# f32 weights cast on ScalarE and VectorE, and the second pass's first norm and two thirds of gate and up moved into the last attention periods

**Profiler page.** One profiled execution on the slowest core, in us unless ns is written; L12 is line 12 of the kernel. 1 busy time (PEld: TensorE's weight loads), 2 busy tenths in 40 slices (PEclk: granted clock), 3 DMA queues, 4 the chain that ended last, 5 costly groups with the idle time before them and its releaser, 6 DMA issues.

```text
span 1707.6 us, 25917 instructions; the slowest of 8 cores (1689.4 to 1707.6 us)
## 1 busy us (share of the span) xinstructions
PE 1522.8 (89%) x8800; PEld 731.4 (43%) x8800; DVE 696.1 (41%) x1092; ACT 580.4 (34%) x1171; POOL 286.5 (17%) x511
## 2 busy tenths in 40 slices
PE   0487898988989872999999999999999999999997
PEld 0243444444444440444444444444444444444443
DVE  1664777767767641223214224214223223223212
ACT  1264767667676651211112112111111211211111
POOL 1112343343434343001001001001001001001000
PEclk9998999999999996899999999999999999999999
DMA  9464577677774777501201201202102202102101
GB/s 154 101 105 116 151 172 138 181 148 158 189 131 148 154 226 275 197 1 62 87 1 62 87 1 67 83 1 75 74 1 74 75 1 75 74 1 75 50 1 62
DMA packets 114429, 163.53 MB, mean 96 GB/s; under 512 B 71997, under 2 KB 73021, under 8 KB 113598
## 3 DMA queue, kind: packets, MB, share of 16 engines
q1 hardware_dynamic: 105022, 120.45, 22.4%
q0 software_dynamic: 9280, 41.42, 13.9%
HBM read 144.55 MB, written 60.82 MB: 120 GB/s over the span
## 4 chain that ended last, share of the span: by engine, by line
PE 72%; SPq 7%; DMA 6%; DVE 6%; issue 4%; POOL 3%; ACT 1%; DVEq 0%; POOLq 0%; ACTq 0%
PE ps L698 20%; PE ps L709 19%; PE ps L684 19%; SPq L291 4%; DMA arena<-x 4%; PE ps L553 3%; PE ps L586 2%; DMA v_d<-arena 2%; SPq L332 1%; DVE stat L860 1%; DVE stat L861 1%; PE ps L529 1%; PE ps L569 1%; POOL arena L429 1%; PE ps L666 1%
## 5 line engine op out<-in xcount | busy, mean ns | idle before, releaser
L698 PE MATMUL ps<-arena 128*128 128x512 bf16 x1536 | 364.5, 380 | 1.0 <-DVE arena L988 1.0
L709 PE MATMUL ps<-arena 128*128 128x512 bf16 x1536 | 363.3, 379 | 0.0
L684 PE MATMUL ps<-arena 128*128 128x512 bf16 x1536 | 336.3, 379 | 0.0
L1015 DVE SCALAR_TENSOR_TENSOR arena<-ps,arena 128x512 bf16<-128x512 f32 x192 | 132.7, 691 | 498.1 <-PE ps L709 498.1
L843 ACT ACTIVATE arena<-ps 128x512 bf16<-128x512 f32 x192 | 114.4, 596 | 505.8 <-PE ps L698 505.8
L403 POOL TENSOR_SCALAR stat<-stat 128x1 f32<-128x1 f32 x128 | 29.6, 231 | 1307.3 <-DVE stat L864 1305.3
L698 PEld LDWEIGHTS ps<-arena 128*128 128x128 bf16 x1536 | 150.5, 98 | 183.2 <-issue 3.0
L709 PEld LDWEIGHTS ps<-arena 128*128 128x128 bf16 x1536 | 150.4, 98 | 181.9 <-issue 1.1
L684 PEld LDWEIGHTS ps<-arena 128*128 128x128 bf16 x1536 | 149.4, 98 | 176.3
L788 ACT ACTIVATE arena<-ps,ngmax 128x128 bf16<-128x128 f32 x512 | 145.5, 368 | 61.2 <-DVE ngmax L925 61.2
L553 PE MATMUL ps<-arena 128*128 128x512 bf16 x512 | 127.7, 396 | 21.9 <-ACT arena L750 21.2
(11 more groups left out here) (67 smaller groups left out, 1394.2 us busy)
## 6 DMA issues: line engine op xcount, KB each, us to landing
arena<-x SPq DMA_DIRECT2D x64, 512.0 KB, 5.5
arena<-x_d SPq DMA_DIRECT2D x64, 512.0 KB, 5.0
x_d<-arena POOLq DMA_DIRECT2D x32, 512.0 KB, 4.9
y<-arena SPq DMA_DIRECT2D x32, 512.0 KB, 2.7
v_d<-arena SPq DMA_DIRECT2D x16, 512.0 KB, 7.1
arena<-v_d SPq DMA_DIRECT2D x256, 32.0 KB
arena<-wg_b SPq DMA_DIRECT2D x3, 2048.0 KB, 21.6
arena<-wu_b SPq DMA_DIRECT2D x3, 2048.0 KB, 24.8
```

Of the source, the lines that this page charges most:

```text
L684: mm = e.matmul(ps[:, b, :], hb[:, k, s * 128:(s + 1) * 128], wd[:, k, half * 512:(half + 1) * 512], start=(k == 0), stop=(k == 23))
L698: mm = e.matmul(ps[:, m % 2, :], wg[:, k, m * 128:(m + 1) * 128], xT2[:, k, :], start=(k == 0), stop=(k == 7))
L709: mm = e.matmul(ps[:, 2 + m % 2, :], wu[:, k, m * 128:(m + 1) * 128], xT2[:, k, :], start=(k == 0), stop=(k == 7))
L1015: e.scalar_tensor_tensor(hb[:, m, :], ps[:, 2 + m % 2, :], QSCALE, hb[:, m, :], ALU.mult, ALU.mult).then_inc(v_h, 1)
```

**Old kernel.**

- median of 3 runs: 1706.67 us (1703.85 to 1707.28)
- the profiled execution: 1709.19 us, span 1707.6 us on the slowest core
- TensorE matmul busy: 1522.8 us (89%)
- VectorE, ScalarE, GpSimd busy: 696.1, 580.4, 286.5 us
- share of the chain that ended last: PE 72%, SyncE's queue 7%, DMA 6%, DVE 6%, issue 4%, POOL 3%

**Computes.**

```python
# x: (4, 8192, 1024) f32; w_gate, w_up: (3072, 1024) int32; w_down: (1024, 3072) int32
def attn(x, Wq, bq, Wdown, bdown, Wup, bup, Wout, bout):
    q = x @ Wq + bq
    kv = (x @ Wdown + bdown) @ Wup + bup          # latent of 256
    q = q.reshape(B, T, 16, 64)
    k, v = jnp.split(kv.reshape(B, T, 16, 128), 2, axis=-1)
    ...                                           # (rope is computed by the reference's helper)
    att = softmax(jnp.einsum('bthd,btgd->bthg', q, k) / 8)   # heads against heads, per token
    return jnp.einsum('bthg,btgd->bthd', att, v).reshape(B, T, D) @ Wout + bout
def ffn(x, w_gate, w_up, w_down):                 # each weight times 1/127
    h = silu(x @ wg.T) * (x @ wu.T)
    return h @ wd.T
x = x + layernorm(attn(layernorm(x)))
x = x + layernorm(ffn(layernorm(x)))
```

**Modification.** The attention weights come over SyncE's queue as f32, into buffers that are not yet in use, and ScalarE and VectorE write the bf16 copies. Only the output projection's weight still comes through GpSimd's casting queue, once the query weight has landed. The first period has its own order of pieces (latent, keys, values 0 to 3, queries). The arena is laid out anew, so that the second pass's input, norm and two thirds of gate and up lie where the last attention periods no longer need the space. Tile 0's norm of the second pass takes the place of a first-pass norm in the period before the last and is done inside it and the last one; its transposes stand between the last turn and attend, and the last two output projections stand behind the first gate group. In the second pass the norm of the next tile moves among the gate and up groups, with four norm buffers instead of two.

```diff
-for _nm, _b in (("wq", 16384), ("wdn", 4096), ("wk", 4096), ("xT", 8192), ("xln", 8192), ("xin", 8192),
-                ("qp0", 16384), ("kk0", 16384), ("wv", 4096), ("lat", 2048), ("vtm", 8192), ("bv", 2048),
-                ("aoT", 8192), ("wo", 16384), ("xm", 8192), ("xr", 12288), ("bo", 4096),
-                ("qp1", 16384), ("kk1", 16384), ("vz", 16512), ("P", 4096), ("PT", 4096), ("rz", 4096)):
+for _nm, _b in (("wq", 16384), ("wdn", 4096), ("wk", 4096), ("xT", 8192), ("wv", 4096), ("lat", 2048), ("vtm", 8192),
+                ("bv", 2048), ("xln", 8192), ("xin", 8192), ("qp0", 16384), ("kk0", 16384), ("qp1", 16384),
+                ("kk1", 16384), ("rz", 4096), ("vz", 16512), ("P", 4096), ("PT", 4096),
+                ("aoT", 8192), ("wo", 16384), ("xm", 8192), ("xr", 12288), ("bo", 4096)):
...
+SB2["xi"] = SB1["xin"]
+SB2["xln2"] = SB1["xln"]
+SB2["xT2"] = (SB1["kk1"][0], 8192)
...
+            if T == -1:
+                if part == 0:
+                    return
+                if s == 0:
+                    xp(0, 2)
+                    xp(0, 3)
+                elif s == 1:
+                    lat(0, 0)
+                    lat(0, 1)
+                elif s <= 5:
+                    keys(0, 2 * s - 4)
+                    keys(0, 2 * s - 3)
+                elif s == 6:
+                    for i in range(4):
+                        values(0, i)
+                elif s <= 14:
+                    queries(0, s - 7)
...
             load_xin(0, 0)
+            e.dma_start(c_bias, cb_bias).then_inc(s_const, 16)
             load_xin(0, 1)
+            e.dma_start(c_ident, cb_ident).then_inc(s_const, 16)
+            e.dma_start(wdn_f, wdn_r.rearrange("(k p) n -> p k n", p=128)).then_inc(s_wdn, 16)
...
+            e.dma_start(wk_f, wk_r.rearrange("(k p) n -> p k n", p=128)).then_inc(s_wk, 16)
...
+            e.dma_start(wv_f, wv_r.rearrange("(k p) n -> p k n", p=128)).then_inc(s_wv, 16)
+            for i in range(4):
+                if i == 2:
+                    load_xin(1, 0)
+                    load_xin(1, 1)
+                e.dma_start(wq_f[:, 2 * i:2 * i + 2, :],
+                            wq_r.rearrange("(k p) n -> p k n", p=128)[:, 2 * i:2 * i + 2, :]).then_inc(s_wqf[i], 16)
...
             for T in range(-1, TILES):
+                if T == TILES - 1:
+                    e.wait_ge(p_q, 8 * TILES)
+                    for i in range(NCAST):
+                        e.wait_ge(s_cast[i], 48)
+                    load_wg(0)
+                    load_wg(1)
                 if T >= 0:
                     turn_v(T, 1)
                     load_xr(T, 0)
+                if T == TILES - 1:
+                    e.wait_ge(p_s, NQ * (TILES - 1))
+                    load_wu(0)
+                    load_wu(1)
+                    e.wait_ge(p_v, 8 * TILES)
+                    e.wait_ge(v_v, 4 * TILES)
+                    e.wait_ge(s_vs, 32 * TILES)
+                    load_wg(2)
                 if T + 2 < TILES:
                     load_xin(T + 2, 2)
                     load_xin(T + 2, 3)
+                elif T + 2 == TILES:
+                    load_xi(0, 2)
+                    load_xi(0, 3)
...
+                elif T + 3 == TILES:
+                    load_xi(0, 0)
+                    load_xi(0, 1)
...
             e.wait_ge(p_s, NQ * TILES)
-            for s in range(SUB):
-                load_xi(0, s)
+            load_wu(2)
+            load_xi(1, 0)
+            load_xi(1, 1)
...
-            for s in range(SUB):
-                xp2(0, s)
+            wout(TILES - 1, 5)
+            turn(NO * TILES - 1)
+            xp2(0, 0)
+            xp2(0, 1)
+            attend(NO * TILES - 1)
+            xp2(0, 2)
+            xp2(0, 3)
...
                     mm.then_inc(p_g, 1)
+                    if u == 0 and m == 0:
+                        wout(TILES - 1, 6)
+                        wout(TILES - 1, 7)
...
+            e.wait_ge(s_wdn, 16)
+            e.copy(wdn, wdn_f).then_inc(a_wdn, 1)
...
+                if T == -1 and s in (4, 7):
+                    for k in (0, 2) if s == 4 else (4, 6):
+                        e.wait_ge(s_wqf[k // 2], 16)
+                        e.copy(wq[:, k, :], wq_f[:, k, :]).then_inc(a_wq, 1)
...
+                if T == -1 and s in (4, 7):
+                    for k in (1, 3) if s == 4 else (5, 7):
+                        e.wait_ge(s_wqf[k // 2], 16)
+                        e.tensor_copy(wq[:, k, :], wq_f[:, k, :]).then_inc(v_wq, 1)
```

More of the change, by code:

```diff
@@ L152, in build_program @@
         s_const = sem("const")
-        s_bvo = sem("bvo")
-        s_wdn, s_wk, s_wq, s_wv, s_wo = (sem("load_" + n) for n in ("wdn", "wk", "wq", "wv", "wo"))
+        s_bvo, s_mask = sem("bvo"), [sem("mask%d" % i) for i in range(2)]
+        s_wqf = [sem("wq_f%d" % i) for i in range(4)]
+        s_wdn, s_wk, s_wv, s_wo = (sem("load_" + n) for n in ("wdn", "wk", "wv", "wo"))
         s_cast = [sem("cast%d" % i) for i in range(NCAST)]
@@ L178, in build_program @@
         a_bq, a_xln, a_lat, a_k, a_q, a_v = (sem("a_" + n) for n in ("bq", "xln", "lat", "k", "q", "v"))
+        a_wdn, a_wk, a_wv, a_wq, v_wq = (sem(n) for n in ("a_wdn", "a_wk", "a_wv", "a_wq", "v_wq"))
         a_exp, a_lnz, a_rz, a_wo = (sem("a_" + n) for n in ("exp", "lnz", "rz", "wo"))
@@ L189, in build_program, with ring_bank @@
         B_S, B_T, B_O, B_Z, B_RING = 0, 2, 3, 4, 5
-        def ring_bank(name):
-            return B_RING + RING.index(name) % 3
+        def ring_bank(kind, i, t):
+            first = t == 0 and (kind in ("lat", "k", "q") or (kind, i // 2) == ("xp", 1) or (kind, i // 4) == ("v", 0))
+            first = first or (t == 1 and (kind, i // 2) == ("xp", 0))
+            return B_RING + (RING_FIRST if first else RING).index("%s%d" % (kind, i)) % 3
         def dense(T, s, part, xp, lat, keys, queries, values, wout):
-            if part == 0:
+            if T == -1:
[15 more added lines that the diff above has]
+                    queries(0, s - 7)
+                else:
+                    xp(1, 0)
+                    xp(1, 1)
+            elif part == 0:
                 if s == 0:
@@ L259, in sp_program @@
         def sp_program(e):
[L260 to L266, removed]
             def load_xin(t, s):
@@ L291, in turn_v, with load_wg, load_wu, load_xi @@
                     e.dma_start(dst, src).then_inc(s_vz, 16)
+            def load_wg(i):
+                e.dma_start(wg[:, i, :, :], wg_b.rearrange("(k p) n -> p k n", p=128)[:, :, i * 1024:(i + 1) * 1024]
+                            ).then_inc(s_wg[i], 16)
+            def load_wu(i):
+                e.dma_start(wu[:, i, :, :], wu_b.rearrange("(k p) n -> p k n", p=128)[:, :, i * 1024:(i + 1) * 1024]
+                            ).then_inc(s_wu[i], 16)
+            def load_xi(u, s):
+                n = 4 * u + s
+                e.wait_ge(s_x1[n % 3], 16 * (n // 3 + 1))
+                if n >= 2:
+                    e.wait_ge(a_xn2, n - 1)
+                else:
+                    e.wait_ge(a_xln, 4 * TILES)
+                e.dma_start(xi[:, n % 2, :], x1_d[x_rows(u, s), :]).then_inc(s_xi[n % 2], 16)
             def load_xr(t, s):
@@ L318, in sp_program @@
                     turn_v(T + 1, 0)
[L319 to L334, removed]
                 if T >= 0:
@@ L377, in sp_program @@
                 if u + 1 < TILES:
-                    for s in range(SUB):
-                        load_xi(u + 1, s)
+                    load_xi(u + 1, 2)
+                    load_xi(u + 1, 3)
+                if u + 2 < TILES:
+                    load_xi(u + 2, 0)
+                    load_xi(u + 2, 1)
                 store_y(u, 0)
@@ L435, in ln1 @@
                     root(LN1, s, v_var1, 4 * t + s + 1, g_nb1)
+                elif t == TILES:
+                    root(LN2, s, v_var2, s + 1, g_nb2)
             for s in range(SUB):
                 ln1(0, s)
+            e.wait_ge(s_wqf[3], 16)
+            e.dma_start(wo, wo_r.rearrange("(k p) n -> p k n", p=128)).then_inc(s_wo, 16)
             for T in range(-1, TILES):
@@ L455, in gp_program @@
             add_x1(TILES - 1, 3)
-            for s in range(SUB):
-                root(LN2, s, v_var2, s + 1, g_nb2)
             for u in range(TILES):
[L459 to L467, removed]
+                if u + 1 < TILES:
+                    for s in range(SUB):
+                        root(LN2, s, v_var2, 4 * (u + 1) + s + 1, g_nb2)
+                for s in range(SUB):
                     root(LN3, s, v_var3, 4 * u + s + 1, g_nb3)
@@ L504, in free_ring @@
             def free_ring(name, T):
-                n = len(RING) * T + RING.index(name) - 3
-                while n >= -2 * len(RING) and not wait_read(RING[n % len(RING)], n // len(RING)):
+                order = RING_FIRST if T == -1 else RING
+                n = order.index(name) - 3
+                while T >= -2:
+                    if n < 0:
+                        T -= 1
```

(119 more changed lines are left out.)

100 lines of the change are left out of this document (42 added, 58 removed).

**Predicted.** With TensorE back to back in the second pass, only two places where it starves, start and transition, could gain: 1706.7 - 31 - 40 = 1636 us, plus a little for the last period, 1638; 8 times in 10 between 1622 and 1658.

**Outcome.** The edit saved 2.7% of the run time.

The changed kernel took 1661.6 us (median; 1659.8 to 1663.7) against 1706.9 us, a ratio of 0.973 with a 95% interval of 0.9716 to 0.9744: 45 us, or 2.7%, faster. The prediction had 1638 us and a range that ended at 1658. The profiled execution took 1663.65 us, with a span of 1662.1 us on its slowest core, core 5.

A forecast was written before the change was run, and what follows sets the result against it.

The forecast's parts named there:

- TensorE is back to back in the second pass, and what is won ahead of it is won at the end.: Second pass, from 689 us on: TensorE is never idle, so nothing changes inside and each microsecond won earlier counts fully.
- The transition gives 40 us: Last attend step to first gate group: 689.3 - 641.1 less some 8 us for transposes and output projections, 40 us won.
- The start gives 31 us: Before the first scores: input and latent weight loaded first bring them from 99.6 to near 68 us, 31 us earlier.
- this sum: Start: loads in by about 48 us, a few microseconds of casting, some 16 for eight query groups; first scores near 68.
- The periods that follow keep their length.: Attention periods between the first scores and the transition: claimed to stay as long as before.
- the 2 us set aside: Last attention period: a little added, 2 us, for four weight loads SyncE issues before a residual row and the values' last turn.
- The way to the other side.: Strongest case for a slower kernel: slow plain loads plus a held values' turn, ending at 1722 us; slower had chance 0.02.
- Plain f32 loads at half the rate: Start, part of the slower case: plain f32 loads run at half the rate, so first scores come at 115 us.
- The held values' turn: Last period, part of the slower case: four early weight loads delay the values' turn by as much as the transition gives.

**Why the kernel is faster, and why the prediction missed.**

**The main cause.** The 45 us are the gap between the last attend step and the first gate group, which shrank from 47.7 to 2.9 us on core 5, the slowest core after; the other changes nearly cancel (start 19.9 us less, attention tiles 17.7 more, second pass 2.5 more). In the kernel before, tile 0's second-pass norm stood behind the last residual rows and adds in the order of SyncE and GpSimd, so that TensorE idled through a chain of transfer, adds, roots, scaling and transposes. Its longest wait there, core 7 before, ends with the norm's scaling on ScalarE (L825):

```profile
675.97 1.01 PE L666 MATMUL ps<-c_ident,arena 128*128 128x128 bf16 x8 [25.40 <-ACT arena L825]
```

With the norm alone put back there, and the weights still loaded early, the gap was 36.0 us in the mean of 8 cores (47.6 before, 3.0 after) and the kernel took 1688.8 us instead of 1661.6. So the norm's place is worth 33.0 us of the gap and 27 us of the time. The other 11.6 us of the gap went with the norm still in its old place, where the early weight loads let the last residual rows land sooner, but in that run tile 7 was 7.9 us longer than in the kernel before. So the second gain, the 20 us before the first scores, was nearly eaten by the attention tiles behind them (11.6 us of growth in the mean).

**TensorE is back to back in the second pass, and what is won ahead of it is won at the end.** Right. The second pass went from 1018.1 to 1020.6 us on core 5, with two output projections of 4.3 us moved into it.

**The transition gives 40 us, as the weights and tile 0's norm are ready before the last attend.** Right in mechanism and nearly in size: 44.8 us of gap less 2.5 in the second pass, 42.3 us.

**The start gives 31 us, as cast weights keep the DMA engines from the input until the first scores.** The size was off, 19.9 us on core 5, and a part of the reason was wrong. The DMA engines were not full until 99.6 us. Windows of the kernel before, core 7, with the granted clock, the DMA engines' busy share and GB/s as the last three numbers:

```profile
60.00:70.00 10.00, 8.61 (x34) 3.24 (x32) 3.80 (x5) 5.35 (x8) 1.64 (x2) 1.00 0.20 60
80.00:90.00 10.00, 6.80 (x23) 2.10 (x22) 5.38 (x9) 4.24 (x7) 1.05 (x3) 0.80 0.00 0
```

So from 60 us on the start was mostly the engines' own work. Nor did casting by DMA cost anything: with the four weights cast by GpSimd's queue again and all else as changed, the first scores came at 74.5 us in the mean instead of 79.0. With that and the old order of the engines' work they came at 84.7, so that the new order gave 10.2 us and the casts on ScalarE and VectorE took 4.5. The 14.4 us that are left to the 99.1 of the kernel before are put down to the new order of the transfers; no run tested it, or which transfer mattered. The Trainium skill, "DMA: Bandwidth & Descriptors", section "Rules for kernel authors", says that spreading transfers over the issuing engines does not help bandwidth, as all run on the same 16 DMA engines. The runs agree in so far as moving 7 MB of weights from GpSimd's queue to SyncE's gained nothing: 79.0 us against 74.5.

The step of this sum that failed lies behind the loads. The last piece of the query weight was to be in at 48 us, and it landed at 48.3, in part by luck: the rate from 20 to 40 us was 321 GB/s and not 213, but from 10 to 20 us the DMA engines were busy for a share of 0.45 only. From there to the first scores the sum had 20 us, and 31 were measured: 5.8 until the query groups began, 19.0 in place of 16 for the eight query groups, 5.2 for a wait between them, 1.1 for the last copy. Windows of the changed kernel, core 5, and one row of TensorE's:

```profile
10.00:20.00 10.00, 2.02 (x16) 1.55 (x16) 3.18 (x6) 5.66 (x5) 0.26 (x1) 1.00 0.45 126
40.00:50.00 10.00, 6.75 (x17) 1.72 (x17) 9.60 (x16) 4.87 (x7) 1.01 (x1) 0.67 0.64 136
50.00:60.00 10.00, 7.43 (x18) 2.36 (x19) 2.69 (x5) 5.91 (x7) 2.71 (x7) 0.51 0.82 121
```

```profile
40.03 3.18 PE L605 MATMUL ps<-arena 128*128 128x512 bf16 x8 [3.72 <-DVE arena L989]
```

TensorE had been busy for 9.4 of the 20 us from 20 to 40 us. It was then granted 0.67 and 0.51 of the clock; 0.51 is the lower of its two levels, 1.2 GHz. The 8 matmuls at 40.0 us took 3.2 us, where the first gate group's 8, of the same shape, take 1.9. And from 67.4 to 72.6 us TensorE waited for VectorE, which was waiting for a row of tile 1's input. SyncE issued that row only at 57.3 us, as two mask loads stand ahead of it that wait for the last cast of the query weight, whose f32 copy lay in their place; and it took 12.7 us beside the casting load of the output projection's weight. The chain of the changed kernel, core 5, has both:

```profile
26.59 21.75 DMA arena<-wq_r
...
57.27 12.67 DMA arena<-x
70.10 0.69 DVE stat L948
```

**"The periods that follow keep their length."** This is the step that failed: the price of the moved work in the attention tiles was put at nothing, but for 2 us in the last one. With the start's 11 us it makes the whole miss. The first pass from first scores to last attend went from 541.5 to 559.2 us on core 5:

- Tile 6 went from 63.5 to 71.0 us (69.9 in the mean). It had been the short period, as there was no norm of a later tile in it. The second pass's norm filled the slots that stood empty, and those were not free. With the norm cut to 8 columns per instruction tile 6 took 66.8 us in the mean, with the norm out of it 63.4. So 6.4 us of the transition's gain were paid for here, 3.1 of them for the columns' work; what the other 3.3 are is open.
- Tile 7 went from 55.7 to 64.3 us (54.9 to 59.3 in the mean, and up to 67.1 on core 2). Two gate loads of 2 MB each had been put ahead of the values' write to DRAM, which then took 17.8 us instead of 5.2, and the attend step that needed the values stopped TensorE for 5.3 us; the granted clock fell to 0.82 from 600 to 620 us. With the write put first it took 5.2 us again and tile 7 54.8 in the mean, but the second pass then took 4.0 us more, as its third gate group waited for the next transfer in line. The prediction named this order and set 2 us aside for it; it measured 8.6 on the slowest core.
- Tiles 0 to 5 together grew 1.6 us on core 5; no run was made on that.

The account of the miss on core 5: 11.1 us at the start, 17.7 in the attention tiles, less 2.3 that the transition gave beyond the 40, less the 2 us set aside. That is 24.5 us in the profiled execution, against 1661.6 - 1638 = 23.6 us.

**The way to the other side.** Plain f32 loads at half the rate did not show: the same window of 20 to 40 us that had 213 GB/s in the kernel before has 321 in the changed one, core 5, last column. The page counts the bytes written, and a plain load writes twice those of a casting one (the whole execution moved 163.5 MB before and 167.2 after), so this is no saving by itself:

```profile
20.00:40.00 20.00, 9.36 (x38) 4.06 (x38) 13.58 (x11) 9.38 (x9) 2.11 (x6) 0.98 1.01 321
```

The held values' turn did show, but with tile 7 longer by 4.4 us in the mean and 8.6 on core 5, and not by the whole of the transition's gain.

**What to carry to other kernels.**

When one pass follows another, look at which instruction queues the next pass's first work stands behind: here a norm whose input had been on its way to DRAM since 205 us (tile 0's last row, core 7 before) waited for the last rows of the pass before. Before work is moved into "idle" slots, compare a period that has that kind of work with one that has not (in the kernel before 69.0 us, the mean of tiles 1 to 5, against tile 6's 63.5), for the difference is the price. And a large early load is only free if no small transfer that the critical path needs comes after it on the same queue.

**What the runs showed of the hardware that was not expected.**

A DMA that casts f32 to bf16 as it loads was no slower for this start than plain loads with casts on ScalarE and VectorE: first scores at 74.5 us against 79.0 in the mean of 8 cores, with 7 MB of weights either way.

The cores of one program differ by more than the effects in question: in one execution of the changed kernel tile 7 took from 53.6 to 67.1 us, and the spans went from 1637.7 to 1662.1 us. The time is the slowest core's, so the stalls of a few cores set it.
